# A routed-memory scan on one core: the PE loop written out, first loads and stores moved, fewer rank operations

## Chip, cores and metric

The kernel runs on one core of a Trainium2 chip. The metric is the device time of one execution in microseconds. Matrix products run on TensorE (PE; its weight loads are shown apart as PEld), elementwise work on VectorE (DVE), ScalarE (ACT) and GpSimd (POOL); SyncE (SP) issues nearly all transfers.

## What is computed

64 images of 16 patches and 64 texts of 128 tokens are embedded into 144 positions of 256 numbers each. An attention-like cell runs over the 144 positions in turn, then a layer of two chosen experts out of eight follows. The cell is what matters here, cut to its core:

```python
def step(S, inp):                      # S: (64 rows, 4 blocks, 32, 32)
    logits_t, k_t, v_t, beta_t, q_t = inp
    _, idx = jax.lax.top_k(logits_t, 2)
    sm = jax.nn.softmax(logits_t, axis=-1)
    uw = mask_of(idx) * sm
    uw = uw / (uw.sum(-1, keepdims=True) + 1e-08)
    kn = k_t / (norm(k_t) + 1e-06)
    delta = v_t - jnp.einsum('bnij,bnj->bni', S, kn)
    S_upd = jnp.tanh(beta_t[..., None] * S + delta[..., :, None] * kn[..., None, :])
    S_new = (1.0 - uw[..., None, None]) * S + uw[..., None, None] * S_upd
    Sq = jnp.einsum('bnij,bj->bni', S_new, q_t)
    out_t = jnp.einsum('bn,bnd->bd', sm, Sq * (Sq * jax.nn.sigmoid(Sq)))
    return (S_new, out_t)
S_final, outs = jax.lax.scan(step, S0, (logits, k, v, beta, q))    # 144 steps
h = h + outs @ W_out.T
```

## The kernel before

The kernel is a row of blocks. Inside a block every engine has its own program and the engines meet only through semaphores; at the end of a block all engines wait for each other.

**Projection block** (L232 to L540). 18 groups of 8 positions are embedded, normalised and projected to keys, values, beta, queries and router logits. SP stores each group's operands to DRAM: `store` (eight transfers, L216), `store_columns` (keys and queries turned, L221 and L223) and `compact` (L228, beta from DRAM to DRAM). At the end SP loads the scan's first operands, `load_key_rows` (L132, 16 transfers) and `load_value_rows` (L138, L142). POOL gathers the embedding rows and then has nothing left to do.

**Router block** (L551 to L633). SP stores the last group, loads the first key columns (`load_key_columns`, four times L123 and L125; it waits first for the key stores and for POOL's memset of that buffer, `kt_clear`, L577), and stores the routes: twelve transfers (L568), two for each part that DVE has finished, times two halves. DVE works out the softmax and the two best of four logits: it counts for each block how many others beat it (`rank`, L605 to L607, six pairs of three operations, each linked to the one before by a semaphore), turns that into weights and copies the transposed weights to `routeT` (L624, L625). The block ends when the route stores have landed (`route_out`).

**Scan block** (L681 to L990). 144 steps, each in two halves X = 0 and 1 that follow each other in a software pipeline. In a half PE computes the outer products (L866, 16 matmul records, preceded by the waits for `delta`, the decayed state and a seed), reads the state with the keys (`retrieve`, L837), opens the next accumulation (`open_arg`, L854) and brings in values and beta (L844, L850). ACT applies tanh (L802, L804) and seeds the next half (L798). DVE weighs the result (L930, twice), takes the residual (L924), writes the new state (L936) and decays it for PE (L920). POOL multiplies the state by beta (L773, from `brep`) and by what is kept (L777, from `route`). The scan is cut into batches of `TG` = 8 steps, for which operands are double-buffered; a loop body `BODY` is two batches, 16 steps, and there are `BODIES` = 9 of them. Each engine has its own loop over bodies with the last one or two written out: PE eight passes and one written out, DVE the same, ACT one written out, seven passes and one written out, POOL nine passes, SP its own. In a loop body the semaphores are compared with register values, outside with constants. PE's loop is

```python
with pe.Fori(0, BODIES - 1) as i:
    body(i, False)
body(BODIES - 1, True)
retrieve(T, 0, 1)
```

At the scan block's start SP issues the first route loads (`load_route`, four transfers, L686) and behind them the first two beta loads (`load_brep`, four transfers each, L694), and POOL's first product waits for the first of these.

After the scan come the output projection, the expert layer and the stores of the result. The change doesn't touch them.

Of the kernel before, what the change touches and what calls it, by code (L numbers as in the profile page):

```python
# [20 lines left out]
P = 128  # L21
ALU = mybir.AluOpType
# [5 lines left out]
ds = bass.ds  # L28
# [5 lines left out]
def early_fusion_kernel(nc, patches, wtok, idx, embs, wtxt, w_in, w_proj, b_beta, w_out,  # L34
# [40 lines left out]
    with ExitStack() as whole:  # L75
# [70 lines left out]
        with ExitStack() as ctx:  # L146
# [32 lines left out]
            cmp = sb(ctx, "cmp", [P, TILES])  # L179
# [52 lines left out]
            with nc.Block() as block:  # L232
                @block.sync
                def _(sp):
# [20 lines left out]
                    load_value_rows(sp, 0, 0)  # L255

                @block.gpsimd
                def _(pool):
# [24 lines left out]
                    with pool.Fori(0, TG_TXT // XS) as i:  # L283
                        for u in range(XS):
                            gather(i * XS + u, u)

# [263 lines left out]

            with nc.Block() as block:  # L551
                @block.sync
                def _(sp):
# [6 lines left out]
                    for u in range(2):  # L560
                        sp.wait_ge(kqT_stored[u], 16 * NG + PRIMED)
                    sp.wait_ge(kt_clear, 1)
                    load_key_columns(sp, 0, 0)
                    for k in range(3):
                        sp.wait_ge(routeT_ready, 2 * k + 2)
                        for h in range(2):
                            for tp in range(2):
                                sp.dma_start(  # L568
                                    route_d[:, CT * k:CT * k + CT, :, tp, h].rearrange("g k n s -> (k n) g s"),
                                    routeT[0:NB * CT, k, h, B * tp:B * tp + B].rearrange("p (g s) -> p g s", g=NB)  # L570
                                ).then_inc(route_out, 16)
                    sp.wait_ge(route_out, 16 * 12)

                @block.gpsimd
                def _(pool):
                    pool.wait_ge(patch_h, IG)
                    nc.gpsimd.memset(KT, 0.0).then_inc(kt_clear, 1)  # L577
                    pool.wait_ge(p2_ps, NG + PRIMED)
                    nc.gpsimd.memset(KV[:, 1], 0.0).then_inc(kv_clear, 1)

                @block.scalar
                def _(act):
                    act.wait_ge(logits_centred, 1)
                    nc.scalar.activation(ex[:], ex[:], ACT.Exp).then_inc(exp_ready, 1)

                @block.vector
                def _(dve):
# [15 lines left out]
                    for m in range(4):  # L603
                        for n in range(m + 1, 4):
                            link(nc.vector.tensor_tensor(cmp[:], router_lg[:, :, m], router_lg[:, :, n], ALU.is_ge))  # L605
                            link(nc.vector.tensor_tensor(rank[:, :, n], rank[:, :, n], cmp[:], ALU.add))
                            link(nc.vector.scalar_tensor_tensor(rank[:, :, m], rank[:, :, m], 1.0, cmp[:],  # L607
                                                                ALU.add, ALU.subtract))
# [28 lines left out]
        with scan:  # L637
# [42 lines left out]

            with nc.Block() as block:  # L681
                @block.sync
                def _(sp):
# [7 lines left out]

                    def load_brep(k, q):
                        for g in range(NB):
                            sp.dma_start(  # L694
                                brep[NS * g:NS * g + NS, q],
                                beta_d[2 * g + 1:2 * g + 2, ds(k * 2, 2)].rearrange("o t s f -> o t (s f)").to_broadcast(
                                    [NS, 2, 2 * UNIT])).then_inc(brep_in[q], 16)
# [25 lines left out]
                    def batch(b, v, first, last):  # L723
                        for p in range(4):
                            if not (last and p >= 2):
                                sp.wait_ge(decayed_ready, b * 16 + (4 * p + 4))
                                load_brep(b * 4 + (p + 2), p % 2)
# [23 lines left out]
                    for q in range(2):  # L751
                        load_brep(q, q)
# [40 lines left out]
                def _(act):  # L793
# [27 lines left out]

                    seed((0, 0))
# [7 lines left out]
                def _(pe):  # L830
# [78 lines left out]
                    with pe.Fori(0, BODIES - 1) as i:  # L909
                        body(i, False)  # L910
                    body(BODIES - 1, True)
# [717 lines left out]
```

## Time and profile before

| what | value |
|---|---|
| three timed runs, median | 1878.46 us (1871.96 to 1882.34) |
| profiled execution, its own time | 1875.47 us |
| span of the profiled execution | 1873.7 us |
| mean granted clock of PE | 0.949 |
| projection block | 0 to 356.6 us |
| router block | 356.6 to 384.6 us |
| scan block | 384.6 to about 1600 us |
| PE, DVE, ACT, POOL busy | 88%, 74%, 45%, 65% of the span |

The profile is one execution, recorded instruction by instruction. The busy shares are means over blocks with different limits, so the table by stretches and the rows of single instructions tell more. A name followed by q, as DVEq, is an engine's instruction queue: its register operations and branches aren't counted as busy. "Idle before" a row is the time in which the engine had nothing running, with what ended it; "issue" there stands for time in which nothing that the profile knows was waited for.

### The profile page before, as it was taken

The page shows a single profiled execution, that of the slowest core. Times are in us where ns is not written, and L with a number is a line of the kernel's source. Part 1 is how long each engine was busy: PE and PEld are TensorE (multiplying, and loading weights), DVE is VectorE, ACT ScalarE, POOL GpSimd, SP SyncE. Part 2 cuts the span into 40 slices and gives each one's busy share as a digit, 9 for nine tenths or more (in the row PEclk, how much of TensorE's full clock was granted, in tenths as well). Part 3 has the DMA queues.
Part 4 walks back from the last instruction along what each step waited for, and adds up shares of the span by engine and source line. Part 5 has one row for each costly group of instructions (what it writes and reads, how often), then busy time and mean ns, then how long its engine had stood idle before and what let it go on. Part 6 is the DMA issues. An engine that isn't in the chain of part 4 may idle for free. (4 is left out here: it accounts for less than half of the span.)

```text
span 1873.7 us, 42952 instructions
## 1 busy us (share of the span) xinstructions
PE 1649.1 (88%) x13554; PEld 1083.3 (58%) x13554; DVE 1386.5 (74%) x2482; ACT 836.1 (45%) x1490; POOL 1209.7 (65%) x1123
## 2 busy tenths in 40 slices
PE   7999999469989989899899899899899999398774
PEld 5666666236656656556566566566566665265773
DVE  4556555459969979879789789799799998286654
ACT  2555545224434434434344344344344444265566
POOL 6544420148868868868778688688688887462430
PEclk9999999779989989989999899899899999699997
DMA  3233232354534644545445364355355551431007
GB/s 120 64 87 86 70 88 77 95 100 97 115 73 107 117 75 108 111 71 108 104 93 100 90 112 95 75 115 104 87 115 99 99 114 37 114 104 30 1 1 202
DMA packets 176567, 171.47 MB, mean 92 GB/s; under 512 B 61557, under 2 KB 160368, under 8 KB 166788
## 3 DMA queue, kind: packets, MB, share of 16 engines
q1 hardware_dynamic: 171124, 167.95, 40.7%
q0 software_dynamic: 5120, 1.05, 0.6%
q8 instruction: 121, 1.98, 0.5%
q14 instruction: 58, 0.48, 0.1%
q10 hardware_dynamic: 144, 0.01, 0.0%
HBM read 139.74 MB, written 44.02 MB: 98 GB/s over the span
## 5 line engine op out<-in xcount | busy, mean ns | idle before, releaser
L777 POOL TENSOR_TENSOR keep<-S,route 128x512 f32<-128x512 f32 x576 | 607.1, 1076 | 0.0
L773 POOL TENSOR_TENSOR decayed<-S,brep 128x512 f32<-128x512 f32 x288 | 374.5, 1300 | 253.3 <-DVE S L936 223.6
L866 PEld LDWEIGHTS ps<-delta,KV 16*128 16x128 f32 x4608 | 308.9, 189 | 320.6 <-DVE delta L924 173.6
L866 PE MATMUL ps<-delta,KV 16*128 16x128 f32 x4608 | 422.0, 301 | 76.8 <-issue 53.5
L930 DVE TENSOR_TENSOR ps<-ps,route 128x512 f32<-128x512 f32 x576 | 399.8, 694 | 93.9 <-ACT ps L802 85.2
L802 ACT ACTIVATE ps<-ps 128x512 f32<-128x512 f32 x288 | 167.6, 582 | 675.4 <-PE ps L866 675.4
L936 DVE TENSOR_TENSOR S<-ps,keep 128x1024 f32<-128x1024 f32 x288 | 352.6, 1224 | 26.0
L850 PE MATMUL ps<-KV,consts_sb 128*128 128x512 f32 x576 | 299.8, 602 | 17.1 <-DVE zero L961 17.1
L920 DVE TENSOR_TENSOR ps<-ps,S 128x512 f32<-128x512 f32 x288 | 202.6, 704 | 59.2 <-DVE S L936 48.6
L854 PE MATMUL ps<-zero 128*128 128x512 bf16 x576 | 224.4, 390 | 0.0
L278 POOL DMA_INDIRECT xcat<-emb_dram,rel_g x128 | 127.8, 999 | 120.8 <-DVE xcat L302 80.9
L837 PE MATMUL ps<-S,held 128*32 128x128 f32 x4640 | 203.2, 293 | 2.4 <-DVE S L936 2.4
L798 ACT ACTIVATE ps<-decayed 128x512 f32<-128x512 f32 x288 | 173.3, 602 | 52.3 <-POOL decayed L773 37.3
L844 PE MATMUL ps<-KV,consts_sb 128*128 128x256 f32 x580 | 176.9, 387 | 0.0
L804 ACT ACTIVATE ps<-ps 128x512 f32<-128x512 f32 x288 | 166.5, 578 | 0.0
L837 PEld LDWEIGHTS ps<-S,held 128*32 128x32 f32 x4640 | 135.0, 158 | 39.0 <-issue 2.8
L850 PEld LDWEIGHTS ps<-KV,consts_sb 128*128 128x128 f32 x576 | 111.9, 195 | 33.3 <-issue 17.5
L854 PEld LDWEIGHTS ps<-zero 128*128 128x128 bf16 x576 | 56.0, 97 | 117.4 <-issue 117.3
L844 PEld LDWEIGHTS ps<-KV,consts_sb 128*128 128x128 f32 x580 | 115.7, 200 | 9.5 <-issue 1.5
L924 DVE TENSOR_TENSOR delta<-ps,consts_sb 128x256 f32<-128x256 f32 x290 | 119.9, 413 | 1.7 <-PE ps L837 1.7
L519 PE MATMUL ps<-wproj_sb,KV 128*128 128x420 f32 x288 | 107.2, 526 | 8.6 <-DVE KV L356 8.6
L479 PE MATMUL ps<-wtxt_sb,xcatT 128*128 128x256 f32 (+1 forms) x384 | 88.4, 379 | 0.0
(174 smaller groups left out, 1669.2 us busy)
## 6 DMA issues: line engine op xcount, KB each, us to landing
brep<-beta_dram SPq DMA_DIRECT2D x288, 256.0 KB, 4.8
kvb_dram<-opb SPq DMA_DIRECT2D x144, 96.0 KB
route<-route_dram SPq DMA_DIRECT2D x72, 128.0 KB, 2.9
out_dram<-held SPq DMA_DIRECT2D x36, 256.0 KB, 3.1
keyT_dram<-kT SPq DMA_DIRECT2D x18, 256.0 KB, 2.4
beta_dram<-kvb_dram SPq DMA_DIRECT2D x18, 256.0 KB
KV<-kvb_dram SPq DMA_DIRECT2D x288, 16.0 KB
KV<-kvb_dram SPq DMA_DIRECT2D x36, 128.0 KB
```

The source lines that it names most:

```text
L773: nc.gpsimd.tensor_tensor(decayed[:, X], S[:, at(1, X)], brep[:, (r // 2) % 2, r % 2, X * UNIT:(X + 1) * UNIT], ALU.mult).then_inc(decayed ...
L777: nc.gpsimd.tensor_tensor(grouped(keep[:, at(a, X)]), grouped(S[:, at(a, X)]), weight(r, 1, a, X), ALU.mult).then_inc(keep_ready, 1)
L798: nc.scalar.activation(ARG[1][X], decayed[:, X], ACT.Copy).then_inc(seed_b, 1)
L802: nc.scalar.activation(NEW[1][X], ARG[1][X], ACT.Tanh).then_inc(tanh_ready, 1)
L837: mm = nc.tensor.matmul(ps[32 * c:32 * c + 32, X, m * P:(m + 1) * P], key_columns(r // TG, r % TG, s), S[:, f0:f0 + P], start=False, stop= ...
L844: nc.tensor.matmul(R[X], spread_v, KV[:, r // TG, r % TG, 2 * X:2 * X + 2, :].rearrange("p m f -> p (m f)"), start=True, stop=False)
L850: nc.tensor.matmul(BETA, spread_b[X], KV[:, r // TG, r % TG].rearrange("p x f -> p (x f)"), start=True, stop=True).then_inc(beta_ps, 1)
L854: nc.tensor.matmul(ARG[a][X], zero16[:, 0:P], zero16[:], start=True, stop=False).then_inc(arg_open[a], 1)
L866: mm = nc.tensor.matmul(ARG[a][X][:, u * P:(u + 1) * P], KV[32 * c:32 * c + 16, r // TG, r % TG, 2 * X + m, :], delta[32 * c:32 * c + 16, ...
L920: nc.vector.tensor_tensor(ARG[0][X], BETA, S[:, at(0, X)], ALU.mult).then_inc(decay_a, 1)
L930: nc.vector.tensor_tensor(grouped(NEW[a][X]), grouped(NEW[a][X]), weight(r, 0, a, X), ALU.mult).then_inc(scaled_ready, 1)
L936: nc.vector.tensor_tensor(S[:, of_half(X)], new_half(X), keep[:, of_half(X)], ALU.add).then_inc(state_ready, 2)
```

## The change

1. PE's loop over the scan is replaced by nine bodies written out one after the other. All waits of PE in the scan are then against constants.
2. `load_key_columns(sp, 0, 0)` moves from SP's part of the router block to the end of SP's part of the projection block; it waits there for `kt_clear` and for the key stores of the even groups. The memset of the key-column buffer moves on POOL into the projection block, behind the gathers. SP's wait for the key stores of the odd groups moves behind the route stores.
3. The twelve route stores are split: six stay on SP, six go to ACT's queue behind its exponential, each waiting for the single part that it needs.
4. The rank is counted with 12 operations instead of 18: each block is compared with all blocks behind it at once.
5. The first two beta loads move from SP's queue, behind the route loads, to the head of ACT's scan program.

```diff
@@ projection block, sync
                     load_key_rows(sp, 0, 0, range(4))
                     load_value_rows(sp, 0, 0)
+                    sp.wait_ge(kt_clear, 1)
+                    sp.wait_ge(kqT_stored[0], 16 * NG + PRIMED)
+                    load_key_columns(sp, 0, 0)
@@ projection block, gpsimd
                             gather(i * XS + u, u)
+                    pool.wait_ge(patch_h, IG)
+                    nc.gpsimd.memset(KT, 0.0).then_inc(kt_clear, 1)
@@ router block
+            def store_route(eng, tp):
+                for k in range(3):
+                    for h in range(2):
+                        eng.wait_ge(routeT_ready, 2 * k + h + 1)
+                        eng.dma_start(
+                            route_d[:, CT * k:CT * k + CT, :, tp, h].rearrange("g k n s -> (k n) g s"),
+                            routeT[0:NB * CT, k, h, B * tp:B * tp + B].rearrange("p (g s) -> p g s", g=NB)
+                        ).then_inc(route_out, 16)
+
@@ router block, sync
                     sp.wait_ge(compacted, 16 * NG)
-                    for u in range(2):
-                        sp.wait_ge(kqT_stored[u], 16 * NG + PRIMED)
-                    sp.wait_ge(kt_clear, 1)
-                    load_key_columns(sp, 0, 0)
-                    for k in range(3):
-                        sp.wait_ge(routeT_ready, 2 * k + 2)
-                        for h in range(2):
-                            for tp in range(2):
-                                sp.dma_start(
-                                    route_d[:, CT * k:CT * k + CT, :, tp, h].rearrange("g k n s -> (k n) g s"),
-                                    routeT[0:NB * CT, k, h, B * tp:B * tp + B].rearrange("p (g s) -> p g s", g=NB)
-                                ).then_inc(route_out, 16)
+                    store_route(sp, 0)
+                    sp.wait_ge(kqT_stored[1], 16 * NG + PRIMED)
                     sp.wait_ge(route_out, 16 * 12)
@@ router block, gpsimd
-                    pool.wait_ge(patch_h, IG)
-                    nc.gpsimd.memset(KT, 0.0).then_inc(kt_clear, 1)
@@ router block, scalar
                     nc.scalar.activation(ex[:], ex[:], ACT.Exp).then_inc(exp_ready, 1)
+                    store_route(act, 1)
@@ router block, vector
-                    for m in range(4):
-                        for n in range(m + 1, 4):
-                            link(nc.vector.tensor_tensor(cmp[:], router_lg[:, :, m], router_lg[:, :, n], ALU.is_ge))
-                            link(nc.vector.tensor_tensor(rank[:, :, n], rank[:, :, n], cmp[:], ALU.add))
-                            link(nc.vector.scalar_tensor_tensor(rank[:, :, m], rank[:, :, m], 1.0, cmp[:],
-                                                                ALU.add, ALU.subtract))
+                    for m in range(3):
+                        behind = slice(m + 1, 4)
+                        own = router_lg[:, :, m].unsqueeze(2).to_broadcast([P, TILES, 3 - m])
+                        link(nc.vector.tensor_tensor(cmp[:, :, behind], own, router_lg[:, :, behind], ALU.is_ge))
+                        link(nc.vector.tensor_tensor(rank[:, :, behind], rank[:, :, behind], cmp[:, :, behind], ALU.add))
+                        link(nc.vector.tensor_reduce(tot[:], cmp[:, :, behind], AX.X, ALU.add))
+                        link(nc.vector.scalar_tensor_tensor(rank[:, :, m], rank[:, :, m], float(3 - m), tot[:],
+                                                            ALU.add, ALU.subtract))
@@ scan block (load_brep gets its engine as an argument, and SP's later calls name sp)
                     load_route(0, 0)
-                    for q in range(2):
-                        load_brep(q, q)
@@ scan block, scalar
+                    for q in range(2):
+                        load_brep(act, q, q)
                     seed((0, 0))
@@ scan block, tensor
-                    with pe.Fori(0, BODIES - 1) as i:
-                        body(i, False)
-                    body(BODIES - 1, True)
+                    for i in range(BODIES):
+                        body(i, i == BODIES - 1)
                     retrieve(T, 0, 1)
```

Three places show how the instructions stand. Line numbers of the changed kernel differ by a few: its outer products are L871, retrieve is L842, `open_arg` L859, values L849, beta L855.

PE at the end of the loop body, before: the last half of a pass, the branch, and the first rows of the written-out last body.

```order
L896 REGISTER_ALU
L854 MATMUL ps<-zero 128x512
L909 REGISTER_ALU
L909 COMPARE_AND_BRANCH
L866 MATMUL ps<-delta,KV 128x128 x8
L837 MATMUL ps<-S,held 32x128 x8
L854 MATMUL ps<-zero 128x512
L844 MATMUL ps<-KV,consts_sb 128x256
```

The same place now, between the first body and the second:

```order
L855 MATMUL ps<-KV,consts_sb 128x512
L859 MATMUL ps<-zero 128x512
L871 MATMUL ps<-delta,KV 128x128 x8
L842 MATMUL ps<-S,held 32x128 x8
L859 MATMUL ps<-zero 128x512
L849 MATMUL ps<-KV,consts_sb 128x256
```

The register operations and the branch are gone, and one body follows the other.

SP from the last operand loads of the projection block into the router block, before (L232 is the end of the one, L552 the start of the other):

```order
L138 DMA KV<-kvb_dram 8x32x128 x2
L142 DMA KV<-beta_dram 4x8x512 x2
L232 UNCONDITIONAL_BRANCH
L552 UNCONDITIONAL_BRANCH
L216 DMA kvb_dram<-opb 8x8x384 x8
L221 DMA keyT_dram<-kT 128x4x128
L223 DMA qT_dram<-qT 32x4x128
L228 DMA beta_dram<-kvb_dram 8x64x128 x2
L558 DMA wout_sb<-w_out_dram 128x256
L123 DMA held<-keyT_dram 32x4x128
L125 DMA held<-qT_dram 32x128
```

Now, from the last pair of key-column loads to the route stores:

```order
L123 DMA held<-keyT_dram 32x4x128
L125 DMA held<-qT_dram 32x128
L232 UNCONDITIONAL_BRANCH
L566 UNCONDITIONAL_BRANCH
L216 DMA kvb_dram<-opb 8x8x384 x8
L221 DMA keyT_dram<-kT 128x4x128
L223 DMA qT_dram<-qT 32x4x128
L228 DMA beta_dram<-kvb_dram 8x64x128 x2
L572 DMA wout_sb<-w_out_dram 128x256
L560 DMA route_dram<-xcatT 96x4x16 x6
```

The four pairs of key-column loads moved ahead of the block's end, and six route stores instead of twelve follow the load of `wout_sb`.

ACT in the router block and at the start of the scan, before:

```order
L584 ACT_TABLE_LOAD
L584 ACTIVATE ex<-ex 128x288
L551 UNCONDITIONAL_BRANCH
L792 UNCONDITIONAL_BRANCH
L798 ACTIVATE ps<-decayed 128x512
L802 ACTIVATE ps<-ps 128x512
```

And now:

```order
L586 ACT_TABLE_LOAD
L586 ACTIVATE ex<-ex 128x288
L560 DMA route_dram<-xcatT 96x4x16 x6
L565 UNCONDITIONAL_BRANCH
L795 UNCONDITIONAL_BRANCH
L688 DMA brep<-beta_dram 32x2048 x8
L801 ACTIVATE ps<-decayed 128x512
```

Six route stores stand behind the exponential, and the eight transfers of the first two beta loads ahead of the first seed.

## Rows read from the trace of the kernel before

**Rows 1.** Stretches of 20 us: busy us (count) by engine, granted clock, DMA share, GB/s

```profile
500.00:520.00 20.00, 19.66 (x208) 12.36 (x205) 18.32 (x27) 10.19 (x19) 17.50 (x16) 1.00 0.52 132
520.00:540.00 20.00, 12.30 (x80) 7.30 (x79) 8.00 (x13) 4.17 (x8) 9.06 (x9) 0.74 0.13 31
```

**Rows 2.** Timeline of PE, outer products: start us, us, operation, count, idle before

```profile
413.21 1.16 PE L866 MATMUL ps<-delta,KV 16*128 16x128 f32 x10
...
526.96 0.75 PE L866 MATMUL ps<-delta,KV 16*128 16x128 f32 x4 [5.30 <-issue]
529.96 2.09 PE L866 MATMUL ps<-delta,KV 16*128 16x128 f32 x12 [2.26 <-issue]
...
1465.81 1.50 PE L866 MATMUL ps<-delta,KV 16*128 16x128 f32 x16
...
1581.93 1.50 PE L866 MATMUL ps<-delta,KV 16*128 16x128 f32 x16
```

**Rows 3.** Loop branches of PE, DVE, ACT, POOL: count, ns least/median/most, first and last

```profile
L909 PEldq COMPARE_BRANCH  x8: 83/6256/6404, 520.5 to 1464.7; - x8
...
L966 DVEq COMPARE_BRANCH  x8: 50/56/74, 523.2 to 1467.4; - x8
...
L824 ACTq COMPARE_BRANCH  x7: 40/45/50, 655.7 to 1464.6; - x7
...
L789 POOLq COMPARE_BRANCH  x9: 44/50/62, 515.2 to 1583.3; - x9
```

**Rows 4.** Waits of PE in the scan: line, ended by, us, times, longest

```profile
PE ps L866 <- issue: 53.5, 14, 5.5
```

**Rows 5.** DMA queues of the page: packets, MB, share of 16 engines

```profile
q8 instruction: 121, 1.98, 0.5%
```

**Rows 6.** DVE at its first loop branch: timeline rows, then queue records of two lines

```profile
523.08 0.70 DVE L920 TENSOR_TENSOR ps<-ps,S 128x512 f32<-128x512 f32 x1 [0.19 <-DVE S L936]
532.72 0.70 DVE L930 TENSOR_TENSOR ps<-ps,route 128x512 f32<-128x512 f32 x1 [8.94 <-ACT ps L802]
...
L966 DVEq COMPARE_BRANCH  x1: 74/74/74, 523.2 to 523.2; - x1
...
L929 DVEq FUSED_REGOPS  x1: 64/64/64, 523.6 to 523.6; - x1
```

**Rows 7.** Timeline of SP's queue from the projection block to the scan

```profile
355.03 0.71 SPq L142 DMA_DIRECT2D KV<-beta_dram  x2
...
373.10 0.34 SPq L123 DMA_DIRECT2D held<-keyT_dram  x1
...
376.76 6.16 SPq L568 DMA_DIRECT2D route_dram<-xcatT  x12
...
384.64 1.73 SPq L686 DMA_DIRECT2D route<-route_dram  x4
386.41 23.44 SPq L694 DMA_DIRECT2D brep<-beta_dram  x12
```

**Rows 8.** Timeline of ACT and POOL where the projection block ends

```profile
355.81 0.57 ACT L430 ACTIVATE qT<-ps 32x512 f32<-32x512 f32 x1
...
356.65 4.37 POOL L577 MEMSET held<- 128x5120 f32 x1 [104.32 <-POOLq L232]
```

**Rows 9.** Groups of instructions, shapes apart: busy us, mean ns of one, idle before

```profile
L605 DVE TENSOR_TENSOR cmp<-router_lg 128x72 f32<-128x72 f32 x6 | 1.7, 288 | 0.2
...
L617 DVE TENSOR_REDUCE tot<-ex 128x72 f32<-128x288 f32 x1 | 0.5, 453 | 0.0
```

**Rows 10.** Timeline of DVE: its last operation in the router block

```profile
370.81 0.28 DVE L625 TENSOR_SCALAR xcatT<-ps 96x128 f32<-96x128 f32 x1
```

**Rows 11.** Stretches of 2 us at the scan's start, columns as in rows 1

```profile
386.00:388.00 2.00, 0.71 (x1) 0.50 (x2) 1.13 (x3) 0.00 (x0) 0.00 (x0) 0.50 1.05 279
...
392.00:394.00 2.00, 1.08 (x3) 0.22 (x2) 1.09 (x2) 0.00 (x0) 0.00 (x0) 1.00 1.09 234
```

**Rows 12.** Waits of POOL in the scan, columns as in rows 4

```profile
POOL decayed L773 <- DMA brep<-beta_dram: 29.7, 1, 29.7
```

More of the change, by code:

```diff
@@ L178, in early_fusion_kernel @@
             rank = sb(ctx, "rank", [P, TILES, 4])
-            cmp = sb(ctx, "cmp", [P, TILES])
+            cmp = sb(ctx, "cmp", [P, TILES, 4])
             routeT = xcatT[:, 0:2].rearrange("p j k c -> p (j k) c").rearrange("p (k h) c -> p k h c", k=3)
@@ L679, in new_half, with load_brep @@
                 return ps[:, 5 + X:7 + X, :].rearrange("p k f -> p (k f)")
+            def load_brep(eng, k, q):
+                for g in range(NB):
+                    eng.dma_start(
+                        brep[NS * g:NS * g + NS, q],
+                        beta_d[2 * g + 1:2 * g + 2, ds(k * 2, 2)].rearrange("o t s f -> o t (s f)").to_broadcast(
+                            [NS, 2, 2 * UNIT])).then_inc(brep_in[q], 16)
             with nc.Block() as block:
@@ L690, in load_route @@
                                         route_in[v], 16)
[L692 to L697, printed above, removed]
                     def flush(w, q, steps):
@@ L726, in batch @@
                                 sp.wait_ge(decayed_ready, b * 16 + (4 * p + 4))
-                                load_brep(b * 4 + (p + 2), p % 2)
+                                load_brep(sp, b * 4 + (p + 2), p % 2)
                             if p % 2:
```

## The prediction

> **What bounds the kernel now.** I read the table by stretches first. In the scan (384.6 to 1592 us, 64% of the span) an ordinary stretch of 20 us has TensorE (PE) busy for 19.66 us, VectorE (DVE) for 18.32 and GpSimd (POOL) for 17.50, at full granted clock [rows 1]. PE sets the pace, with DVE close behind. The stretch at 520 us looks different: PE 12.30, DVE 8.00, granted clock 0.74 [rows 1]. The rows of PE say why. Half a step starts with its outer products (L866). In the last 16 steps 30 halves take 1581.93 - 1465.81 = 116.12 us, that is 3.871 each, with no gap. From the half at 413.21 to the one at 1465.81 there are 252 halves, which at 3.871 would take 975.4 us; they take 1052.6. So 77.2 us are lost on the way [rows 2]. They are lost at seven places of one kind: at 521 us PE should have begun its next outer products, began them at 526.96, did 4 of 16 matmul records, stopped again for 2.26 us and went on at 529.96 [rows 2]. The reason shown is "issue": nothing that the profile knows was waited for; 14 such gaps hold 53.5 us [rows 4]. The records of the branches name it: the closing branch of PE's loop (L909) took 6256 ns in the median where it was taken and 83 ns at the least, while the same kind of branch of DVE (L966), ScalarE (ACT, L824) and POOL (L789) took 45 to 56 ns [rows 3]. PE's loop body is two batches, 16 steps, and eight passes have seven taken branches: 77.2 / 7 = 11.03 us each. Of these, 7.6 us are the two gaps (53.5 / 7); the other 3.4 us are the work after them at a granted clock of about half (1.2 of 2.4 GHz), as 0.74 in that stretch shows.
>
> Ahead of the scan SyncE's queue (SP) sets the time: its rows run without a hole that another engine explains, from the loads of the first operands to the twelve route stores, and the scan block opens when these have landed [rows 7].
>
> **The written-out PE loop.** The seven taken branches go, and so does everything behind them: -77.2 us. The last 16 steps of before are already written out on PE, with constants instead of registers in their waits; they run at 3.871, as the loop's do [rows 2]. So nothing is gained beyond the branches, and the same rows are my evidence that a straight stream is fed in time. What is late next at a boundary? The loops of DVE, ACT, POOL and SP stay. DVE is the tightest. Its last operation in a pass (L920) starts at 523.08 and lasts 0.70 us; meanwhile its queue takes the branch at 523.2 and reaches the first wait of the next pass at 523.6 [rows 6], before the operation ends at 523.78. I price it at 0, at most the 0.4 us from 523.2 to 523.6 at each of eight branches, 3 us. ACT and POOL have more room and branches as short [rows 3]: 0, at most the same 3 us, not added to it.
>
> By the Trainium skill ("Runtime: NRT & Kernel Launch", Instruction fetch mechanics) the fetch runs ahead in sequence only, and a taken branch to a place outside what the engine holds waits for a fetch. By that rule the whole 77.2 us go, and the trace agrees so far: the long branches are PE's alone.
>
> **First key columns loaded earlier.** The eight loads take SP from 373.10 to 376.76, 3.66 us, in the router block [rows 7]. They now stand at the end of the projection block, behind SP's last load there, which ends at 355.03 + 0.71 = 355.74 [rows 7]. That block was closed by ACT, whose last operation ends at 356.38, and the next one opened at 356.65 [rows 8]. Now SP ends last, at about 355.74 + 3.66 = 359.40, and with the same 0.27 us the router block opens at 359.67: everything behind it is 3.0 us later. The two added waits of SP cost nothing: the key-column buffer is cleared by POOL, which sat idle for 104 us before that memset [rows 8] and now does it in that time, and the key stores that it needs stand ahead of the twenty operand loads in the same queue. Net: +3.0 - 3.7 = -0.7 us. Bounds: -3.7 if the block did not open later, +3.0 if the last group's operand stores, which now come right behind these loads in the queue, land later by as much as the loads take.
>
> **Route stores split.** Twelve stores take 6.16 us of SP [rows 7]; six go to ACT. What waits for them is the end of the block. SP's share falls by 3.1 us. ACT's six need the routes, which DVE finishes at 370.81 + 0.28 [rows 10], so about 374 at the latest after the shift, and even at twice SP's price for one they end by 380, about when SP's are landed: -3.1 us, bounds -3.1 and -1.
>
> **Fewer rank operations.** 18 operations of 72 elements, 0.288 us each, become 12 of 72 to 216 elements. A reduction over 288 took 0.453 us [rows 9], so a new one lies between 0.29 and 0.46: 3.5 to 5.5 us against 5.2, and some 0.2 less in links. On the path it is worth 0: the routes were ready at 371.1 and SP took them up at 376.76 [rows 7, 10], 5.6 us of cover; after the other edits SP takes them up near 376.1, and the routes are ready at 372 to 374.5.
>
> **First beta loads on ACT.** They were issued 1.77 us into the block, behind the route loads (384.64 to 386.41) [rows 7], and POOL waited for them, 29.7 us in all [rows 12]. Issued at once they could gain 1.77 us. But the transfers were already full: the mean busy share of the DMA engines is 1.05 and 1.09 in the stretches behind the first issue [rows 11], and routes and beta rows must both land. I take 0, bounds -1.8 and 0. ACT has nothing to do until POOL's first result, so the eight issues on it are covered.
>
> By the Trainium skill ("DMA: Bandwidth & Descriptors", Rules for kernel authors) issuing from several engines saves issue time but no bandwidth. That speaks against a gain here, and the trace agrees with its 1.05 and 1.09. By it the term is 0, as taken; if issue time alone decided, the sum would be 1.8 us lower.
>
> **Sum.** -77.2 - 0.7 - 3.1 = -81.0 us. The profiled execution took 1875.47 us (span 1873.7), so 1794.5 for it. It lies 3.0 us below the median of the three timed runs (1878.46; 1871.96 to 1882.34); the mean of all four is 1877.1, so I expect 1796 to 1797.5.
>
> **Rivals.**
> 1. The other loops stall too, and PE's stall hid it. Behind its branch DVE waited 8.94 us for ACT [rows 6], so a second gap like PE's 2.26 us, or a first one of 5.3, could lie inside it. Price: 8 x 2.26 to 8 x 5.3 = 18 to 42 us, giving 1814 to 1839. Against it: branches of 45 to 56 ns [rows 3], and DVE's queue at the next pass's first wait 0.4 us after its branch [rows 6].
> 2. The straight stream stalls: slower than before. If PE had to wait, at each instruction block that it fetches, as it did for its second gap (2.26 us), the 121 packets of the instruction queue [rows 5] would cost 273 us less the 81 saved: 2067 us. It is slower from 81 / 121 = 0.67 us a block. Against it: 30 halves in a row at 3.871, without a loop, and every pass of the loop after its first two gaps [rows 2].
> 3. The change does not remove the gaps, because they belong to something else that comes every 16 steps (operand loads, routes). Then only the 3.8 us ahead of the scan are left: 1873, no change. Against it: the operand loads come every 8 steps and there is no gap in the middle of a pass; the branch's own record holds the first gap.
> 4. The front gives nothing, since the later start of the router block eats it: 1800. It lies in the forecast's range.
>
> **How the numbers follow.** Forecast with rival 4: 0.88. Rival 1: 0.06, rival 2: 0.02, rival 3: 0.04. The likeliest time is 1797. Range of the forecast: from the lowest run with the best bounds (1871.96 - 77.2 - 3.7 - 3.1 - 1.8 = 1786) to the highest run with the loop term less 3 us and the front at nothing (1882.34 - 74.2 = 1808). The two ends together are unlikely, so 1787 to 1808 holds over 8 in 10, and the other three cases stay outside. Half a percent, 9 us, is about what a measurement of this kernel can tell from no change. Faster: forecast and rival 1, 0.94. Same: rival 3, 0.04. Slower: rival 2, 0.02.
>
> **What would show it.** The outer products should start every 3.87 us from the third half on, without an "issue" gap on PE and with a granted clock of 1.00 in each stretch to the end of the scan; no branch record on PE in it. At each 16th step the wait of DVE for ACT should be as short as elsewhere; a wait of 2 us or more there is rival 1. Gaps of PE at even spacing, anywhere, are rival 2. The router block should open near 359.7 and the scan block near 380.9, and POOL's first product should start 9.5 us behind that; if it comes sooner, the beta term was wrong, and if the scan block opens at 384, the key columns' term.

## The result, and the profile after

The changed kernel takes 1791.68 us (median of 4 runs, 1789.91 to 1795.76) against 1879.99 for the kernel before (median of 4, 1871.96 to 1882.34): a ratio of 0.9541, 95% interval 0.9506 to 0.9575. The forecast was 1797, range 1787 to 1808. The profiled execution took 1793.11 us (span 1791.2, mean granted clock 0.968), 82.4 us less than that of before; the sum had been 81.0 less.

The stretches of 20 us first, columns as in [rows 1]:

```profile
500.00:520.00 20.00, 19.66 (x193) 11.96 (x191) 18.36 (x27) 9.60 (x18) 17.50 (x17) 1.00 0.63 144
520.00:540.00 20.00, 19.66 (x199) 12.42 (x198) 18.39 (x27) 8.37 (x15) 17.44 (x16) 1.00 0.42 81
```

The first reads as it did before. The second held the first taken branch, with PE busy for 12.30 us at a clock of 0.74 [rows 1]; now it is like its neighbour. The timeline of PE's outer products (L871 now) shows the same from the scan's start to its end:

```profile
390.06 1.99 PE L871 MATMUL ps<-delta,KV 16*128 16x128 f32 x16 [3.65 <-ACT ps L801]
...
396.54 2.52 PE L871 MATMUL ps<-delta,KV 16*128 16x128 f32 x16
...
407.80 1.50 PE L871 MATMUL ps<-delta,KV 16*128 16x128 f32 x16
...
520.05 1.50 PE L871 MATMUL ps<-delta,KV 16*128 16x128 f32 x16
523.92 1.50 PE L871 MATMUL ps<-delta,KV 16*128 16x128 f32 x16
527.79 1.50 PE L871 MATMUL ps<-delta,KV 16*128 16x128 f32 x16
...
1503.24 1.50 PE L871 MATMUL ps<-delta,KV 16*128 16x128 f32 x16
```

Halves stand 3.87 us apart, also at 520 us. From the fourth half to the one that answers to the last shown in [rows 2], 283 halves, they take 1503.24 - 407.80 = 1095.44 us; before it was 1581.93 - 409.34 = 1172.59 (the 409.34 is before's fourth half). The difference is 77.15 us. The gaps of [rows 4] have gone, and the page's instruction queue, 121 packets before [rows 5], now reads:

```profile
q8 instruction: 97, 1.59, 0.4%
```

The front of the scan, from the timelines of SP, POOL and ACT's queue of the kernel after (to be read against [rows 7, 8]):

```profile
355.81 0.34 SPq L123 DMA_DIRECT2D held<-keyT_dram  x1
...
359.91 5.18 SPq L216 DMA_DIRECT2D kvb_dram<-opb  x8
...
366.18 3.61 SPq L228 DMA_DIRECT2D beta_dram<-kvb_dram  x2
...
373.22 2.94 SPq L560 DMA_DIRECT2D route_dram<-xcatT  x6
377.92 1.73 SPq L698 DMA_DIRECT2D route<-route_dram  x4
...
359.84 3.51 POOL L581 MEMSET KV<- 128x4096 f32 x1 [103.05 <-POOLq L232]
388.02 1.26 POOL L776 TENSOR_TENSOR decayed<-S,brep 128x512 f32<-128x512 f32 x1 [24.67 <-DMA brep<-beta_dram]
...
371.17 3.00 ACTq L560 DMA_DIRECT2D route_dram<-xcatT  x6
377.92 3.69 ACTq L688 DMA_DIRECT2D brep<-beta_dram  x8
```

The router block opens at 359.84 instead of 356.65, the scan block at 377.92 instead of 384.64, and POOL's first product starts at 388.02 instead of 394.15, 6.13 us earlier. But the fourth half starts only 1.54 us earlier (407.80 against 409.34). So 4.6 us of what the front had gained are given back within three halves. The rows at 390.06 and 396.54 show how: 1.99 and 2.52 us for sixteen records that later take 1.50.

So the time went like this, in us from trace to trace: router block's start +3.2, router block -9.9, POOL's first product behind the scan's opening +0.6, first three halves +4.6, the halves after them -77.15, everything behind them -3.8; together -82.5, the difference of the spans.

### The profile page after: what moved, and what is told of

Read it like the earlier page. It is cut to its first block and busy times, and to the rows that moved or that the text cites. A ratio compares the mean times of both kernels' runs of the same rounds, so it can differ in the third digit from the quotient of the medians.

```text
span 1791.2 us, 42010 instructions
## 1 busy us (share of the span) xinstructions
PE 1629.5 (91%) x13554; PEld 1072.1 (60%) x13554; DVE 1385.0 (77%) x2476; ACT 836.5 (47%) x1490; POOL 1209.9 (68%) x1123
## 5 line engine op out<-in xcount | busy, mean ns | idle before, releaser
L871 PEld LDWEIGHTS ps<-delta,KV 16*128 16x128 f32 x4608 | 302.8, 186 | 263.5 <-DVE delta L928 181.8
L871 PE MATMUL ps<-delta,KV 16*128 16x128 f32 x4608 | 412.8, 297 | 23.8 <-ACT ps L801 4.2
L855 PE MATMUL ps<-KV,consts_sb 128*128 128x512 f32 x576 | 296.9, 597 | 9.3 <-DVE zero L965 9.3
L859 PE MATMUL ps<-zero 128*128 128x512 bf16 x576 | 222.6, 386 | 0.0
L842 PE MATMUL ps<-S,held 128*32 128x128 f32 x4640 | 200.7, 291 | 2.4 <-DVE S L940 2.4
L849 PE MATMUL ps<-KV,consts_sb 128*128 128x256 f32 x580 | 174.1, 382 | 0.0
L842 PEld LDWEIGHTS ps<-S,held 128*32 128x32 f32 x4640 | 134.0, 158 | 38.2 <-DVE S L940 2.4
L855 PEld LDWEIGHTS ps<-KV,consts_sb 128*128 128x128 f32 x576 | 110.2, 191 | 24.8 <-issue 9.7
L859 PEld LDWEIGHTS ps<-zero 128*128 128x128 bf16 x576 | 55.9, 97 | 114.9 <-issue 114.8
L849 PEld LDWEIGHTS ps<-KV,consts_sb 128*128 128x128 f32 x580 | 114.2, 197 | 9.1 <-issue 1.5
```

Source lines behind the costliest of these rows:

```text
L842: mm = nc.tensor.matmul(ps[32 * c:32 * c + 32, X, m * P:(m + 1) * P], key_columns(r // TG, r % TG, s), S[:, f0:f0 + P], start=False, stop= ...
L849: nc.tensor.matmul(R[X], spread_v, KV[:, r // TG, r % TG, 2 * X:2 * X + 2, :].rearrange("p m f -> p (m f)"), start=True, stop=False)
L855: nc.tensor.matmul(BETA, spread_b[X], KV[:, r // TG, r % TG].rearrange("p x f -> p (x f)"), start=True, stop=True).then_inc(beta_ps, 1)
L859: nc.tensor.matmul(ARG[a][X], zero16[:, 0:P], zero16[:], start=True, stop=False).then_inc(arg_open[a], 1)
L871: mm = nc.tensor.matmul(ARG[a][X][:, u * P:(u + 1) * P], KV[32 * c:32 * c + 16, r // TG, r % TG, 2 * X + m, :], delta[32 * c:32 * c + 16, ...
```

## The experiments

| kernel | time, us (range; runs) | ratio to before (interval) |
|---|---|---|
| after | 1791.68 (1789.91 to 1795.76; 4) | 0.9541 (0.9506 to 0.9575) |
| e1_loop_only | 1794.95 (1794.08 to 1798.22; 4) | 0.9542 (0.9483 to 0.9601) |
| e2_all_but_loop | 1866.91 (1855.09 to 1868.43; 4) | 0.9897 (0.9829 to 0.9966) |
| e3_loop32 | 1822.97 (1820.44 to 1825.5; 2) | 0.9685 (0.9607 to 0.9763) |
| e4_all_flat | 1788.18 (1787.52 to 1789.68; 4) | 0.9499 (0.9441 to 0.9557) |
| e5_small_loop | 1747.06 (1 run) | less work |
| e6_middle_loop | 1807.9 (1 run) | less work |
| e7_small_flat | 1746.55 (1 run) | less work |
| e8_beta_on_sp | 1794.2 (1793.53 to 1801.81; 4) | 0.9551 (0.9509 to 0.9593) |
| e9_beta_early | 1793.17 (1792.03 to 1793.61; 4) | 0.9545 (0.9503 to 0.9587) |
| e10_fill_idle | 1788.91 (1785.88 to 1793.83; 6) | 0.9524 (0.9496 to 0.9553) |
| e11_fill_beta_sp | 1790.73 (1789.55 to 1791.39; 6) | 0.9537 (0.951 to 0.9564) |
| e12_all_flat_again | 1788.69 (1787.99 to 1790.28; 6) | 0.9526 (0.9499 to 0.9553) |

Three batches, each on one chip of its own, gave e1 to e4; e5, e6, e8 and e9; and e7 and e10 to e12. The runs of the kernel before spread over 0.7% to 1.6% in each, so single us are told apart by traces, not by medians. Where PE's pace in the scan is compared, the text takes the 283 halves from the fourth to the last but one: 1172.59 us in before, 1095.44 in after.

**Which part does it? The loop alone, and all but the loop.** e1 is before with the last hunk of the change (PE's bodies written out); e2 is after with that hunk undone:

```diff
-                    for i in range(BODIES):
-                        body(i, i == BODIES - 1)
+                    with pe.Fori(0, BODIES - 1) as i:
+                        body(i, False)
+                    body(BODIES - 1, True)
```

> The kernel before with one edit: PE's scan written out. Theory (the taken branch of PE's loop is what is lost, 11.03 us each, seven times): 77 us below the kernel before, about 1799 to 1803, no branch record and no issue gap of PE in the scan; scan halves every 3.871 us. Rival (the front edits carry a good part of the gain): it stays 15 us or more above the changed kernel. By the theory it is 5 to 11 us above the changed kernel, since the scan block opens 6.7 us later.

> The changed kernel with PE's loop put back, so the front edits alone. Theory: seven branches of some 6.2 us and seven pairs of issue gaps are back; 4 to 7 us below the kernel before, which three rounds hardly tell from it. Rival (the front edits carry a good part): 15 us or more below. In its profile the router block should open near 359.8 and the scan block near 377.9, as in the changed kernel.

e1 gives 0.9542, after 0.9541: by the medians the loop is the whole gain. Its 283 halves take 1501.20 - 406.23 = 1094.97 us, as after's do. e2 keeps the gaps. Its record of PE's loop branch (columns as in [rows 3]):

```profile
L914 PEldq COMPARE_BRANCH  x8: 83/6038/6487, 516.3 to 1462.2; - x8
```

e2's 283 halves take 1579.37 - 405.25 = 1174.12 us, 78.7 more than after's, 11.2 for each of seven taken branches. Its span is 1866.6 us, 75.4 more than after's and 7.1 less than before's. Of the 7.1 the fourth half starts 4.1 earlier and the part behind the halves is 4.5 shorter, while the halves themselves take 1.5 longer. Its median is lower than expected (-16 us, interval -6 to -32, where -4 to -7 was expected); with before's own runs from 1872.55 to 1890.98 in that batch, 7 us are inside the interval.

**Per branch, or every 16 steps?** e3 keeps a loop with two bodies in each pass, so three taken branches and the same code in between:

```diff
-                    for i in range(BODIES):
-                        body(i, i == BODIES - 1)
+                    with pe.Fori(0, (BODIES - 1) // 2) as i:
+                        for u in range(2):
+                            body(i * 2 + u, False)
+                    body(BODIES - 1, True)
```

> The changed kernel with PE's scan as a loop of four passes over 32 steps and the last 16 steps written out: three taken branches. Theory (the cost belongs to the taken branch): 3 x 11.03 = 33 us above the changed kernel, gaps 247.7 us of work apart. Rival (something else comes every 16 steps): seven gaps, 77 us above. Second rival (the cost grows with the code that is jumped over): twice the price a branch, 66 us above.

The loop branch's records and, from PE's timeline, the outer products at the first boundary that is left:

```profile
L914 PEldq COMPARE_BRANCH  x4: 83/5616/6389, 640.2 to 1418.9; - x4
...
645.60 0.49 PE L871 MATMUL ps<-delta,KV 16*128 16x128 f32 x4 [4.18 <-issue]
648.85 2.09 PE L871 MATMUL ps<-delta,KV 16*128 16x128 f32 x12 [2.75 <-issue]
```

At 520 us, where before had its first gap, e3's halves follow each other every 3.87 us; the gap is at 645. Its 283 halves take 1536.18 - 405.23 = 1130.95 us, after's plus 35.5: 11.8 for each of three. Something that comes every 16 steps (rival 3) would have left seven gaps. Nor does the price grow with the code that is jumped over as the second rival would have it: that code was twice as long, and a branch costs 11.8 us against 11.2 in e2 and 11.0 in before.

**Do the other loops cost anything?** e4 is after with the loops of POOL, ACT and DVE written out too (three hunks like the one above).

> The changed kernel with the loops of DVE, ACT and POOL in the scan written out as well (SP's stays). Theory (their branches are hidden behind running operations): no change, within 0.5%, halves every 3.871 us. Rival (each of their branches costs a stall that is now on the path): 18 us or more below the changed kernel.

It takes 1788.18 us, and 1788.69 as e12 in another batch: 3 us below after, within the half percent that can't be told from no change. Its 283 halves take 1500.82 - 405.62 = 1095.20 us, 0.2 less than after's. Three loops with 24 branches in all are thus worth 3 us at most, and next to nothing where they stand, against 77 for the seven of PE. Rival 1, at 18 to 42 us, falls. What makes PE's branches dear is not that they are branches. Nor are all of PE's dear: its loop in the projection block (L539), with about a quarter of the records in a pass, branches back in 212 ns in the median in the trace of before:

```profile
L539 PEldq COMPARE_BRANCH  x3: 76/212/236, 106.2 to 247.9; - x3
```

**What makes PE's branch dear? A body that PE can hold.** In the compiled programs PE's loop body is about 165 KB; in a pass of the scan the trace of before has an eighth as many records of DVE as of PE. e5 and e6 are after with PE's loop put back and a smaller body: e6 leaves out half of the matmuls of the outer products (about 132 KB), e5 also half of those that read the state (about 98 KB). Their outputs are therefore not the reference's, and their times are not compared with after's. e7 has e5's work with the bodies written out. Each of the three ran once. In the cut below the matching `stop` flags are left out.

```diff
@@ retrieve (e5 and e7 only)
-                        for m in range(2):
+                        for m in range(1):
@@ outer (e5, e6, e7)
-                            for m in range(2):
+                            for m in range(1):
@@ loop (e5, e6)
-                    for i in range(BODIES):
-                        body(i, i == BODIES - 1)
+                    with pe.Fori(0, BODIES - 1) as i:
+                        body(i, False)
+                    body(BODIES - 1, True)
```

> PE's loop as in the kernel before, seven taken branches, but a shorter body: half of the outer products (second of two column blocks) and half of the reads of the state with the keys are left out, so the result is not the reference's; 22 instead of 38 matmul records a half, 98 KB of PE instructions a pass instead of 165. Theory (the branch is dear because its target is no longer held by PE): a body that is short enough is held, the branch records take 0.1 to 0.3 us and there is no issue gap. Rival (every taken branch of PE that is far enough back costs 6 us, whatever the body): seven branch records of 6 us and gaps of 5 and 2 us as before.

> As the small loop, but only the second column block of the outer products is left out: 30 records a half, 132 KB of PE instructions a pass. By the Trainium skill (Runtime: NRT & Kernel Launch, Instruction fetch mechanics) PE holds 128 KiB, which is 131 KB, so by that rule this body is just too long and the branches take 6 us again; if the room is larger than that page says, they take 0.1 to 0.3 us.

> The same work as e5_small_loop (half of the retrieves and half of the outer products of the scan left out), but with PE's loop written out. Theory that a loop whose body PE can hold costs nothing: e5 took 1747.1 us with seven taken branches of 0.2 us, so this one takes the same within 5 us (1742 to 1752), and the instruction queue, 22 packets in e5, carries some 50 or more, since every instruction is fetched once. Rival, that each taken branch still costs in a way that the gaps don't show (3 us and more each): 1726 or less.

The branch record and the page's instruction queue of e5, then its outer products at the first boundary (510.6 us):

```profile
L914 PEldq COMPARE_BRANCH  x8: 76/208/222, 510.6 to 1348.0; - x8
...
q8 instruction: 22, 0.36, 0.1%
...
507.94 1.05 PE L871 MATMUL ps<-delta,KV 16*128 16x128 f32 x8
511.67 1.05 PE L871 MATMUL ps<-delta,KV 16*128 16x128 f32 x8
515.41 1.05 PE L871 MATMUL ps<-delta,KV 16*128 16x128 f32 x8
```

The same of e6 (boundary at 511.8 us):

```profile
L914 PEldq COMPARE_BRANCH  x8: 83/5044/5276, 511.8 to 1410.3; - x8
...
q8 instruction: 96, 1.57, 0.4%
...
517.08 0.80 PE L871 MATMUL ps<-delta,KV 16*128 16x128 f32 x4 [3.89 <-issue]
520.00 0.80 PE L871 MATMUL ps<-delta,KV 16*128 16x128 f32 x4 [2.13 <-issue]
```

And the instruction queue of e7:

```profile
q8 instruction: 61, 1.00, 0.3%
```

e5's taken branch takes 208 ns and leaves no gap; e6's takes 5044 and leaves the two gaps that before had. The queue tells why: e5 in eight passes and a last body fetches 22 packets, where the same work written out fetches 61, so its loop is fetched once and then run from where it is; e6 fetches 96, or 1.57 MB, more than nine bodies of 132 KB (1.19 MB), so its loop is fetched anew in each pass. And e5 takes as long as e7 (1747.06 and 1746.55; the 283 halves 1053.49 and 1053.58): a loop of that size costs nothing. So it is the size of the body that decides, with the limit between about 98 and 132 KB here.

By the Trainium skill ("Runtime: NRT & Kernel Launch", Instruction fetch mechanics) PE holds 128 KiB of instructions; e5 and e6 agree with that, lying on either side of it. The same section of the Trainium skill says that a branch stalls unless its target is in a window of two blocks of 16 KiB; e5 jumps back by about six blocks in 0.2 us and without a fetch, so there the measurement decides.

**Is the split of the first beta loads a gain?** e8 is after with these loads back on SP, behind the route loads:

```diff
@@ scan block, sync
                     load_route(0, 0)
+                    for q in range(2):
+                        load_brep(sp, q, q)
@@ scan block, scalar
-                    for q in range(2):
-                        load_brep(act, q, q)
                     seed((0, 0))
```

> The changed kernel with the first two beta loads back on SP, behind the route loads. Theory (the transfers are full, and ACT's queue only mixes the second load and the routes into the first): the scan block opens at 377.9 as in the changed kernel, POOL's first product starts 9.5 us behind that instead of 10.1 to 10.7, so 0.6 to 1.2 us sooner; the median within 0.5%. Rival (issue time decides): POOL starts up to 1.8 us later than in the changed kernel.

POOL's first product comes 9.84 us behind the scan's opening in e8 (379.81 to 389.65), 9.51 in before, 9.60 in e1, all with the loads on SP; with the split it is 10.10 in after, 10.45 in e4, 10.76 in e2 and 10.44 in e3 (e10 and e12, below: 10.11 and 9.84; e11, unsplit: 9.27). So the split makes it some 0.7 us later, if anything.

The split has a second effect, 1400 us later, that neither the prediction nor the expectations had. In the last stage ACT and PE turn the result, DVE adds it and SP stores it in 36 transfers, two in each pass of a loop that the change doesn't touch. SP's row of these stores and DVE's last sum, in before and in after, then SP's row in e10 (split) and in e11 (e10 unsplit), which come below:

```profile
1828.67 42.14 SPq L1552 DMA_DIRECT2D out_dram<-held  x36
1860.72 1.22 DVE L1543 TENSOR_TENSOR held<-held,ps 128x1024 f32 x1 [0.71 <-PE ps L1525]
...
1750.21 38.08 SPq L1556 DMA_DIRECT2D out_dram<-held  x36
1782.10 1.22 DVE L1547 TENSOR_TENSOR held<-held,ps 128x1024 f32 x1 [0.72 <-PE ps L1529]
...
1751.63 37.47 SPq L1556 DMA_DIRECT2D out_dram<-held  x36
...
1743.10 42.07 SPq L1556 DMA_DIRECT2D out_dram<-held  x36
```

SP is last: in before it goes on for 8.9 us behind DVE's last sum, in after for 5.0. The 36 stores take 42.0 to 42.1 us in the four traces with the loads on SP (before, e1, e8, e11) and 37.5 to 38.2 in the ten with the split. A pass of SP's loop takes 2.36 to 2.38 us in the four, 2.11 in the ten. e8 against after and e11 against e10 differ in this one edit, so the split is worth some 4 us at the end, more than it costs at the start. Why eight transfers fewer in SP's program make a later loop of SP quicker, no run shows. The medians agree in sign (e8 1794.2 against 1791.68, from different batches; e11, below, 1790.73 against 1788.91 and 1788.69), without being clear of the noise.

e9 goes the other way: e4 with the first of the two beta loads issued in the router block, by ACT, behind its route stores, into room that is free by then:

```diff
@@ router block, scalar
                     store_route(act, 1)
+                    act.wait_ge(compacted, 16 * NG)
+                    load_brep(act, 0, 0)
@@ scan block, scalar
-                    for q in range(2):
-                        load_brep(act, q, q)
+                    load_brep(act, 1, 1)
```

> All loops but SP's written out, and the first beta load issued on ACT's queue in the router block, behind its route stores, into the room of the dead gathered rows; the second stays at the head of the scan. Theory (POOL's start waits for 1.5 MB behind the block's opening): POOL starts 4 to 6 us behind the opening instead of 10, and the kernel is 3 to 5 us below the one with all loops written out (1788), if the route stores do not land later beside the beta transfers; rival: they do, the block opens 2 to 5 us later and nothing is gained.

From e9's timelines of SP and POOL:

```profile
384.07 1.73 SPq L702 DMA_DIRECT2D route<-route_dram  x4
...
393.31 1.26 POOL L780 TENSOR_TENSOR decayed<-S,xcat_or_brep 128x512 f32<-128x512 f32 x1 [29.74 <-DMA route<-route_dram]
```

With beta there early POOL waits for the routes instead, and still 9.24 us. So the wait is for transfers, and not for beta's issue; how much of it is the routes' own and how much the second beta load beside them, e9 doesn't separate. The scan also opens at 384.07 in e9, 5 us later than in e4 (378.86): SP's route stores land 5.2 us behind their issue, in the median, and 1.9 in e4. The early loads delayed the block's end, and nothing is gained (1793.17).

**The slow first halves.** In e1 the scan opens 5.07 us later than in after (382.99 and 377.92), yet its fourth half starts 1.57 us earlier. e1's timeline of PE, and its granted clock where after's is 0.50:

```profile
394.63 1.48 PE L866 MATMUL ps<-delta,KV 16*128 16x128 f32 x16 [2.44 <-ACT ps L798]
...
398.49 1.49 PE L866 MATMUL ps<-delta,KV 16*128 16x128 f32 x16
...
406.23 1.49 PE L866 MATMUL ps<-delta,KV 16*128 16x128 f32 x16
...
398.00:400.00 2.00, 1.93 (x22) 1.13 (x24) 1.70 (x3) 0.00 (x0) 1.45 (x3) 1.00 0.00 0
```

The same stretch of after:

```profile
398.00:400.00 2.00, 2.00 (x24) 1.39 (x24) 0.28 (x1) 0.90 (x2) 1.06 (x2) 0.50 0.00 0
```

PE is busy in both; after runs at 1.2 GHz and e1 at 2.4. Ahead of the first outer products PE was idle for 3.65 us in after and for 2.44 in e1. Does that idle time let the clock fall? e10 is e4 with ten matmuls of zeros in it, e11 is e10 with e8's order of the loads, e12 is e4 once more beside them:

```diff
                     spread_beta(0, 0, 1)
+                    for _ in range(10):
+                        nc.tensor.matmul(ARG[1][1], zero16[:, 0:P], zero16[:], start=True, stop=True)
                     for i in range(BODIES):
```

> e4_all_flat with ten more matmuls of PE (zeros, into a bank that is not used yet) in the 3 us before the first outer products, in which PE sat idle. Theory that this idle time is what lets the granted clock fall at the scan's start: the stretches from 388 to 410 us show 1.00, the first halves come 3.87 us apart as in e1_loop_only, where e4 needed 6.5 for the first; 2.7 us less than e4, so 1785 (1783.5 to 1786.5). Rival, that the clock falls there whatever PE does: the first half takes 6.5 us or more, 1788 to 1792, or more where the ten matmuls at half clock make the outer products late.

> e10_fill_idle with the first beta loads back on SP, behind the route loads. If the split is the small loss that after's trace shows (POOL's first product 10.1 to 10.7 us behind the block's opening where the unsplit order gave 9.5), this opens 0.6 to 1.2 us earlier than e10: 1783.5 to 1785. Rival, that the split is worth its 1.8 us of issue time and the rows only scatter: 1786 to 1788.

> e4_all_flat again, on the chip of e10 and e11, so that their few us are told apart on one chip: 1788 as before (1787 to 1790) by every theory.

e10's timeline of PE and one stretch of its clock:

```profile
387.65 2.32 PE L914 MATMUL ps<-zero 128*128 128x512 bf16 x10
391.45 1.99 PE L870 MATMUL ps<-delta,KV 16*128 16x128 f32 x16 [1.48 <-ACT ps L801]
...
397.93 2.52 PE L870 MATMUL ps<-delta,KV 16*128 16x128 f32 x16
...
398.00:400.00 2.00, 1.93 (x15) 1.64 (x16) 0.70 (x1) 0.00 (x0) 2.00 (x3) 0.50 0.00 0
```

The same of e11:

```profile
387.32 2.32 PE L914 MATMUL ps<-zero 128*128 128x512 bf16 x10
390.22 1.48 PE L870 MATMUL ps<-delta,KV 16*128 16x128 f32 x16 [0.57 <-ACT ps L803]
...
394.08 1.49 PE L870 MATMUL ps<-delta,KV 16*128 16x128 f32 x16
...
398.00:400.00 2.00, 1.93 (x34) 1.46 (x34) 1.87 (x2) 0.52 (x2) 1.58 (x2) 1.00 0.00 0
```

In e10 the idle time shrinks to 1.48 us and the clock falls all the same, for longer than in e12 (idle 3.61, first half 6.59 us); in e9 it falls too, at 398 us, after 2.30, and in e1 it held with 2.44. So the idle time alone doesn't decide, and my theory falls. e11, with 0.57 us, kept the clock, as the theory wanted: its fourth half starts at 401.81, e12's at 405.88. But its stores at the end take 42.07 us against 37.49, so its span is only 0.5 us shorter (1788.0 and 1788.5), and its median (1790.73) is not below e12's 1788.69. What brings the clock down at the scan's start in some executions and not in others stays open.

No version beats after by a measurable amount: e4, e10 and e12 lie 3 us below it.

## Why the prediction was right, point by point

**The loop: right, in size and place.** -77.2 was forecast, -77.15 measured, with halves of 3.87 us, a clock of 1.00 and no branch record; e2 and e3 give 11.2 and 11.8 us for a taken branch where 11.03 was worked out. The cover held: at the boundaries nothing of DVE, ACT or POOL is late next (e4). That PE's branches are long because of what has to be fetched again, no row of before could show; e5 to e7 have shown it.

**Key columns: right.** The router block was to open at 359.67 and opened at 359.84, since SP's loads now end at 359.43 behind the same loads as before. SP's row of the loads has left the router block, 3.66 us.

**Route stores: right.** SP's share is 2.94 us instead of 6.16, -3.2 for a forecast of -3.1, and ACT's six end at 374.17.

**The scan's opening: 377.92 for a forecast of 380.9.** The missing 3 us belong to neither edit. The two beta stores (L228), whose second waits for transfers ahead of it, took 6.72 us in the trace of before:

```profile
362.96 6.72 SPq L228 DMA_DIRECT2D beta_dram<-kvb_dram  x2
```

They took 3.61 in after and 3.71 in e1, whose front is before's; in e1 to e4 and e8 to e12 it is 3.45 to 5.34. Against e1 the two edits come out as forecast: from the first of the last group's stores to the scan's opening e1 needs 382.99 - 358.20 = 24.79 us and after 377.92 - 359.91 = 18.01, 6.78 less, where 3.66 + 3.1 = 6.76 was taken out. The step that failed is that I took before's one row for the time that always passes there.

**Rank: 0, as forecast.** The routes are complete at 372.13 (DVE's last operation) and SP takes them up at 373.22; the cover has shrunk from 5.6 to 1.1 us.

**Beta loads: 0 was forecast; +0.6 was measured at POOL's first product and some -4 at the output stores,** both outside the bounds of -1.8 and 0. At the scan's start the mechanism (transfers, not issue) was right, as e9 shows; that the split could be a little worse had not been allowed for. The step that failed is that the term was worked out only where the loads stand: SP's program is shorter by them, and its last loop, which ends the kernel, runs quicker.

**Missing in the sum: the clock at the scan's start, +4.6 us.** The sum carried the earlier opening through to the end in full. It should have been followed to the first halves, where clock levels of 0.50 and 1.00 alternate [rows 11].

The part behind the halves, -3.8, is code that the change doesn't touch, and all of it lies in the last stage. Here the clock differs too, but it is not the cause. The stage in before and in after, then from ACT's first row of it in e2 (columns as in [rows 1]):

```profile
1823.00:1873.70 50.70, 23.98 (x144) 18.92 (x144) 21.97 (x19) 35.60 (x37) 0.00 (x0) 0.78 0.74 187
```

```profile
1744.40:1791.20 46.80, 21.39 (x146) 16.76 (x145) 22.35 (x19) 35.63 (x37) 0.00 (x0) 0.88 0.77 202
```

```profile
1820.41:1866.60 46.19, 25.19 (x144) 19.94 (x144) 21.80 (x18) 35.60 (x36) 0.00 (x0) 0.79 0.78 205
```

e2 has before's clock and after's time. What sorts the fourteen traces is the pace of SP's stores, and so the beta loads' place.

So the sum came out right to 1.4 us by luck in part, because four terms that it had wrong or lacked nearly cancel: -2.9 at the scan's opening, +0.6 for beta at its start, +4.6 for the clock and -3.8 at the output stores. The loop's term needs none of that.

**The rivals.** 1 (the other loops stall too) fell with e4. 2 (the straight stream stalls) fell with the even halves of after. 3 (gaps that come every 16 steps anyway) fell with e3. 4 (the front gives nothing) can't be told from the forecast by the times: e1, without the front, has the same ratio as after. The traces show what became of it: against before, 6.1 us earlier at POOL's first product, 1.5 at the fourth half, and, from the split of the beta loads and not from the earlier opening, 3.8 more at the output stores.

## What to carry to other kernels

A loop branch is cheap or dear by the size of the engine's loop body: look at the branch's own record and at the instruction queue's packets, and either shrink the body until PE holds it or write the loop out. A gain ahead of a long pipelined stage should be followed to that stage's steady beat before it is counted. One row of a wait for transfers is one draw; where such a row carries a term, its scatter belongs into the bounds. An edit can also show far from its place: compare the trace to its very end, and look at the engine that finishes last.

## What was not expected of the hardware

- PE runs a loop body of about 98 KB again and again without fetching it (22 packets against 61 written out, taken branch 208 ns). At about 132 KB it fetches all of it in each pass, with no part saved (96 packets, branch 5044 ns).
- A taken branch of PE that has to fetch costs 11.0 to 11.8 us in all (before, e2, e3), of which the branch's record shows 5.6 to 6.3 in the median; the rest is a second gap of 1.9 to 2.8 us and the work behind it at half clock.
- At the scan's start the granted clock rose after 3 to 6 us of work and fell again in before, after, e2 to e4, e8 to e10 and e12, for up to 20 us (e8: 0.50 in each stretch of 2 us from 394 to 412 us), but not in e1 and e11. The length of PE's idle time ahead of the first outer products doesn't sort them: the clock fell after 1.48 us (e10), 2.30 (e9) and 2.99 to 3.65 (the others), and held after 2.44 (e1) and 0.57 (e11).
- With eight transfers fewer ahead of it in SP's program, SP's loop over the output stores takes 2.11 us a pass instead of 2.36 to 2.38, the same two stores in each; the reason stays open.
